# Attention sums of two key blocks issued back to back on TensorE, with eight buffers of exponentials

## The chip, the cores and the metric

The program runs on one core of a Trainium2 chip. A core has a matrix engine (TensorE, PE in the profile), a vector engine (VectorE, DVE), a scalar engine (ScalarE, ACT), GpSimd (POOL), and a queue engine (SyncE, SP) that issues transfers. They run side by side and wait for one another on semaphores. The metric is the device time of the whole program in microseconds (us), median of the runs.

## What is computed

One layer of a language model over 8 sequences of 1024 tokens, 256 channels: a hashed embedding, a latent attention with 16 heads of 16 channels, and a feed-forward part with 8 experts (top 2, capacity 2560) and shared experts. The change touches only the attention:

```python
scores = jnp.einsum('bhqd,bhkd->bhqk', q, k) * scale      # 16 heads, 1024 x 1024
scores = jnp.where(causal[None, None], scores, -jnp.inf)
att = jax.nn.softmax(scores, axis=-1)
y = jnp.einsum('bhqk,bhkd->bhqd', att, v)
```

## The kernel before, in words

`prepare` builds indices and folded weights, `towers` does embedding and attention, `experts` the rest. The change is in `towers`.

A **unit** is 4 heads of one sequence: 32 units, `attend(u, b, q, left)`, q = 0 to 3 within batch b (units with q = 0 or 2 are called even, with q = 1 or 3 odd). Each engine runs the same list of units through `in_order`. Between q = 1 and q = 2 stands `between` (the embedding of the batch after the next, the end of the batch before), after q = 3 stand `back` (output projection) and `front2` (queries, keys and values of a later batch).

A unit has 12 **steps**, numbered 0 to 11 (`STEPS`, `NS`): a step is one block of 128 keys against one half (512) of the queries; steps 0 to 3 belong to the first half, 4 to 11 to the second. Steps 0 to 3 and 8 to 11 are diagonal (`DIAG`): they have 512, 384, 256 and 128 query columns. Steps 4 to 7 have 512. In each step:

- TensorE makes the **scores** of the 4 heads into the PSUM tile `st` (line 645, bf16), in two halves p = 0 and 1 of two heads each;
- ScalarE takes their **exponential** into `prob` in SBUF (line 817), one instruction for two heads; GpSimd zeroes the masked half of a diagonal block (line 894);
- TensorE adds the **sums over values** into `pv` (line 660, fp32): 4 heads side by side, each in 32 columns of the array, which the profile shows as two passes of 4 instructions, "x8" and tile "128*32". The scores use the array as a whole.

In the same step TensorE and VectorE work on the **maxima** of the unit two units ahead: `max_block` (lines 597 and 600) makes 4 blocks of scores per step, 48 in a unit, into `sm`, which has 3 PSUM banks, and VectorE reduces each to its row maximum (line 1007, in order). Block k may start only when the block that last held its bank has been reduced, which is block k - 3 nearly everywhere (`MAX_AFTER`). Blocks 16 to 31, of steps 4 to 7, are 512 wide; the others go 128, 256, 384, 512 in turn. The last two units have no such blocks (`left` < 2). At step 1 the maxima of the next unit are turned (`max_turn`, line 605) and split by VectorE into three bf16 parts (`max_parts`).

VectorE also does, after the 4 reductions of a step, one step of a layer norm beside the attention (`norm_step`): statistics of one tile in steps 0 to 7 of an even unit and the variance in step 8, the scaling of one tile in steps 2 to 9 of an odd unit. 26 of the 30 units with maxima have this; units 0, 1, 26 and 27 have not. In even units with a norm ScalarE computes the root before the exponentials of step 11 (`rsqrt`, two table loads).

The order on TensorE within step s is: scores p = 0, block 4s, scores p = 1, block 4s + 1, **the sums of step s - 1** (in step 0 of an odd unit those of step 11 of the unit before), blocks 4s + 2 and 4s + 3. An odd unit ends with the sums of its own step 11. `prob` has four buffers, two steps' worth: the exponentials of step s wait for the sums of step s - 2 (semaphore `a_pv`). `embT`, `res`, `rot` and `rot_b` are buffers of the embedding and of `front2`.

Of the kernel before, what the change touches and what calls it, by code (L numbers as in the profile page):

```python
# [20 lines left out]
ALU = mybir.AluOpType  # L21
ACT = mybir.ActivationFunctionType
# [7 lines left out]
P = 128  # L30
BANK = 512
# [253 lines left out]
def towers(nc, io, keep):  # L285
    with ExitStack() as ctx:
# [20 lines left out]
        big = sb("big", [P, 4, T])  # L307
        xnT = big[:, 2:4]
        yT_raw = big
        embT = sb("embT", [P, T])  # L310
        y = x2
        yT = sb("yT", [P, KT, T])
        parts = sb("parts", [P, 2, 2, PARTS, BANK], BF16)
        res = sb("res", [P, 2, 2, BANK])
        rot, rot_b = sb("rot", [P, BANK]), sb("rot_b", [P, BANK])
        v_next = sb("v_next", [P, TILES, H, DH])
        v = sb("v", [P, TILES, H * VW + DH])
        qa, ka = sb("qa", [P, UB, UH, T], BF16), sb("ka", [P, UB, UH, T], BF16)
        prob = sb("prob", [P, 4, 2, BANK])
        mx = sb("mx", [P, UH, len(MAX_BLOCKS)])  # L320
        nmax = sb("nmax", [P, UH, TILES])
        m_parts, m_res = sb("m_parts", [UH * TILES, PARTS, P], BF16), sb("m_res", [UH * TILES, P])
# [28 lines left out]
        a_st = Steps(sem("scores"), [f"{n}" for n in range(2 * NS)])  # L351
        a_exp = Steps(sem("exps"), [f"{n}" for n in range(2 * NS)], free=2)
        a_mask = Steps(sem("masked"), [f"{2 * s + p}" for s in DIAG for p in range(2)])
        a_pv = Steps(sem("summed"), [f"{s}" for s in range(NS)], free=2)
        a_out = Steps(sem("sums_kept"), ["0", "1"])

        b_pe = Steps(sem("back_pe"), [f"yt{t}" for t in range(TILES)] + [f"z{n}" for n in range(4)]
# [153 lines left out]
        def _(pe):  # L511
# [107 lines left out]
            def attend(u, b, q, left):  # L619
                pe.wait_ge(m_loaded.sem, m_loaded.by(u))  # L620
                if q == 0:
                    pe.wait_ge(v_moved.sem, v_moved.end(b))

                    if left >= UB:
                        pe.wait_ge(f_act.sem, f_act.end(b + 1))
                    else:
                        pe.wait_ge(b_dve.sem, b_dve.by("a3", b - 1))
                if at_first(u):
                    pe.wait_ge(ones_loaded, 16 * UB)
                if q == 2:  # L630

                    if left >= UB + 2:
                        pe.wait_ge(f_act.sem, f_act.by("h3", b + 2))
                    if not at_first(b):
                        pe.wait_ge(b_act.sem, b_act.end(b - 1))
                        pe.wait_ge(b_dve.sem, b_dve.end(b - 1))

                def scores(s, p):
                    c, j = STEPS[s]
                    off = max(0, P * j - BANK * c)  # L640
                    n = 2 * s + p
                    pe.wait_ge(a_exp.sem, a_exp.by(str(n), u) - 2)
                    for x in range(2):
                        hh = 2 * p + x
                        ins = pe.matmul(st[:, hh, off:BANK], ka[0:AUG + PARTS, q, hh, P * j:P * (j + 1)],  # L645
                                        qa[0:AUG + PARTS, q, hh, BANK * c + off:BANK * (c + 1)], start=True, stop=True)
                    ins.then_inc(a_st.sem, 1)

                def sums(u, q, s):
                    c, j = STEPS[s]  # L650
                    off = max(0, P * j - BANK * c)
                    if j == 0:
                        pe.wait_ge(a_out.sem, a_out.by(str(c), u) - 1)
                    if s in DIAG:
                        pe.wait_ge(a_mask.sem, a_mask.by(str(2 * s + 1), u))
                    else:
                        pe.wait_ge(a_exp.sem, a_exp.by(str(2 * s + 1), u))
                    for x in range(UH):
                        hh = UH * q + x
                        ins = pe.matmul(pv[32 * x:32 * (x + 1), off:BANK], v[:, j, VW * hh:VW * hh + 32],  # L660
                                        prob[:, (2 * s + x // 2) % 4, x % 2, off:BANK],
                                        start=(j == 0), stop=(j == 4 * (c + 1) - 1))
                    ins.then_inc(a_pv.sem, 1)

                if left >= 2:
                    slot = (q + 2) % UB
                    pe.wait_ge(aug_loaded[slot].sem, aug_loaded[slot].by(b + (q + 2) // UB))
                for s in range(NS):
                    blocks = [k for k in range(MAX_PER * s, MAX_PER * (s + 1)) if left >= 2]
                    for p in range(2):  # L670
                        scores(s, p)
                        if s * MAX_PER == TURN_AT and p == 0 and left:
                            if left >= 2:
                                pe.wait_ge(m_dve.sem, m_dve.by(f"m{TURN_AT - 3}", u + 2))
                            max_turn(u + 1)
                        for k in blocks[p:p + 1]:
                            max_block(u + 2, (q + 2) % UB, k)
                    if s:
                        sums(u, q, s - 1)
                    elif q % 2:  # L680
                        sums(u - 1, q - 1, NS - 1)
                    for k in blocks[2:]:
                        max_block(u + 2, (q + 2) % UB, k)
                if q % 2:
                    sums(u, q, NS - 1)

            def back(b, more):
                pe.wait_ge(a_out.sem, a_out.before(UB * b + UB))
# [57 lines left out]
        def _(act):  # L746
# [20 lines left out]
            def front2(b):  # L767
                for k in (0, 2):
                    act.wait_ge(f_pe.sem, f_pe.by(f"x{k}", b))
                    a(xnT[:, k // 2, 0:BANK], st[:, k, :], ACT.Copy).then_inc(f_act.sem, 1)  # L770
                for s in range(4):
                    c, side = divmod(s, 2)

                    act.wait_ge(parts_stored[side].sem, parts_stored[side].by(b, 2 * (s // 2)))
                    act.wait_ge(f_pe.sem, f_pe.by(f"c{s}", b))
                    a(parts[:, side, 0, 0, :], st[:, 3 * s % 4, :], ACT.Copy).then_inc(f_act.sem, 1)
                    act.wait_ge(f_dve.sem, f_dve.by(f"rc{s}", b))
                    a(parts[:, side, 0, 1, :], res[:, s % 2, 0, :], ACT.Copy).then_inc(f_act.sem, 1)  # L778
                    act.wait_ge(f_dve.sem, f_dve.by(f"qe{s}", b))
                    a(parts[:, side, 1, 0, :], rot[:], ACT.Copy).then_inc(f_act.sem, 1)  # L780
                    act.wait_ge(f_dve.sem, f_dve.by(f"re{s}", b))
                    a(parts[:, side, 1, 1, :], res[:, s % 2, 1, :], ACT.Copy).then_inc(f_act.sem, 1)
                act.wait_ge(v_moved.sem, v_moved.before(b))
                for k in range(4):
                    act.wait_ge(f_pe.sem, f_pe.by(f"v{k}", b))
                    a(v_next[:, 2 * k:2 * k + 2].rearrange("p t h d -> p (t h d)"), st[:, k, :], ACT.Copy).then_inc(f_act.sem, 1)
# [8 lines left out]
            def attend(u, b, q, left):  # L795
# [13 lines left out]
                for s, (c, j) in enumerate(STEPS):  # L809
                    if norm and q % 2 == 0 and s == NS - 1:  # L810
                        rsqrt(*norm)
                    off = max(0, P * j - BANK * c)
                    act.wait_ge(a_pv.sem, a_pv.by(str(s), u) - 2)
                    for p in range(2):
                        n = 2 * s + p
                        act.wait_ge(a_st.sem, a_st.by(str(n), u))
                        a(prob[:, n % 4, :, off:BANK], st[:, 2 * p:2 * p + 2, off:BANK], ACT.Exp).then_inc(a_exp.sem, 1)  # L817
                    if s == 0 and q % 2:
                        sums_out(u - 1, q - 1, 1)
                    if s - 1 in LAST_OF:  # L820
                        sums_out(u, q, LAST_OF[s - 1])
# [25 lines left out]
        def _(pool):  # L847
# [32 lines left out]
            def attend(u, b, q, left):  # L880
# [4 lines left out]
                for s in range(NS):  # L885
                    c, j = STEPS[s]
                    if s in DIAG:
                        off = P * j - BANK * c
                        for p in range(2):
                            n = 2 * s + p  # L890
                            alone(pool, a_exp.sem, a_exp.by(str(n), u), waited_pool)
                            at = prob[:, n % 4, :, off:off + P]

                            nc.gpsimd.affine_select(out=at, in_=at, compare_op=ALU.is_ge, fill=0.0, base=0,  # L894
                                                    pattern=[[0, 2], [1, P]], channel_multiplier=-1).then_inc(a_mask.sem, 1)
# [8 lines left out]
        def _(dve):  # L904
# [66 lines left out]
            def front2(b):  # L971
# [3 lines left out]
                for s in range(4):  # L975
# [5 lines left out]
                    dve.wait_ge(f_act.sem, f_act.by(f"hc{s}", b))  # L981
                    tt(res[:, s % 2, 0, :], st[:, bank[0], :], parts[:, side, 0, 0, :], ALU.subtract).then_inc(f_dve.sem, 1)
                    dve.wait_ge(f_pe.sem, f_pe.by(f"e{s}", b))
                    tt(rot[:], st[:, bank[1], :], cos[:, cols], ALU.mult).then_inc(f_dve.sem, 1)
                    dve.wait_ge(f_pe.sem, f_pe.by(f"r{s}", b))
                    tt(rot_b[:], st[:, bank[2], :], sin[:, cols], ALU.mult).then_inc(f_dve.sem, 1)
                    dve.wait_ge(f_dve.sem, f_dve.by(f"t2{s}", b))
                    tt(rot[:], rot[:], rot_b[:], ALU.add).then_inc(f_dve.sem, 1)
                    dve.wait_ge(f_dve.sem, f_dve.by(f"qe{s}", b))
                    dve.wait_ge(f_act.sem, f_act.by(f"he{s}", b))  # L990
                    tt(res[:, s % 2, 1, :], rot[:], parts[:, side, 1, 0, :], ALU.subtract).then_inc(f_dve.sem, 1)
                    dve.wait_ge(f_dve.sem, f_dve.by(f"re{s}", b))
                if at_first(b):
                    move_v(0)
# [967 lines left out]
```

## Time and profile before

| | |
|---|---|
| median of 3 runs | 2446.29 us (2445.76 to 2446.78) |
| the profiled execution | 2450.2 us, its span 2448.5 us |
| PE busy | 2145.0 us, 88% |
| DVE busy | 1512.9 us, 62% |
| ACT busy | 1024.6 us, 42% |
| POOL busy | 647.4 us, 26% |
| largest group | L1007, reductions of the maxima: 1536, 764.0 us |
| scores L645 | 1536 instructions, 377.5 us |
| sums L660 | 3072 instructions, 332.6 us |

The share of busy time is a mean over stages. The attention units lie between 197 and 1573 us of the span (in windows of the trace PE is busy 1293 of the 1378 us from 197 to 1575), the experts behind them. A unit and a step are found in the timeline by the scores: two groups of L645 "x2" to a step. PE's matmuls are pipelined, so the distance from start to start, not the shown duration, is what one costs.

### The profile page before, as it was taken

To read this page: it belongs to the slowest core of one execution; us is meant where nothing else is said; L and a number is where in the kernel's file an instruction comes from. 1 tells how busy PE (TensorE), PEld (TensorE's weight loads), DVE (VectorE), ACT (ScalarE), POOL (GpSimd) and SP (SyncE) were. 2 spreads that over 40 slices of the span, in tenths; PEclk is the share of its full clock that TensorE was granted. 3 is DMA by queue.
4 is the path that set the end of the run, shared out by engine and by line. 5 is a ranking of instruction groups with operands and counts; after the bars stand their busy time and mean duration, and the time that the engine had idled before them with its cause. 6 is when DMAs were issued, how large, how long until landed. Compare 5 with 4: busy or idle time off the path is not lost. (4 is left out here: it accounts for less than half of the span.)

```text
span 2448.5 us, 41562 instructions
## 1 busy us (share of the span) xinstructions
PE 2145.0 (88%) x12805; PEld 1304.4 (53%) x12805; DVE 1512.9 (62%) x3217; ACT 1024.6 (42%) x1517; POOL 647.4 (26%) x959
## 2 busy tenths in 40 slices
PE   5699999999999999999999999859986998999890
PEld 4334453453444444444444444347865887888680
DVE  3577768768767767777777777163223544544463
ACT  1216636636636635645645546611112433433110
POOL 2103213113113113113212111115761101000676
PEclk9769999999999999999999999969998999999995
DMA  3515514514514514425424431144664333332786
GB/s 106 130 30 119 109 55 95 144 49 103 133 55 107 128 47 116 117 49 119 120 55 116 105 77 58 51 156 153 214 217 155 112 120 129 108 102 92 226 252 199
DMA packets 185408, 283.42 MB, mean 116 GB/s; under 512 B 22940, under 2 KB 152604, under 8 KB 178972
## 3 DMA queue, kind: packets, MB, share of 16 engines
q1 hardware_dynamic: 170876, 245.30, 36.3%
q0 software_dynamic: 14336, 35.67, 4.8%
q8 instruction: 103, 1.69, 0.3%
q14 instruction: 93, 0.76, 0.1%
HBM read 145.79 MB, written 135.00 MB: 115 GB/s over the span
## 5 line engine op out<-in xcount | busy, mean ns | idle before, releaser
L1007 DVE TENSOR_REDUCE mx<-sm 128x1 f32<-128x512 f32 (+3 forms) x1536 | 764.0, 549 | 134.6 <-PE sm L600 126.1
L817 ACT ACTIVATE prob<-st 128x1024 f32<-128x1024 f32 (+3 forms) x768 | 582.3, 811 | 369.3 <-PE st L645 368.9
L597 PE MATMUL sm<-ka,qa 96*128 96x512 bf16 (+3 forms) x1536 | 489.3, 347 | 44.5 <-DVE mx L1007 20.3
L894 POOL TENSOR_SCALAR_AFFINE_SELECT prob<-prob 128x256 f32<-128x256 f32 x512 | 207.8, 412 | 812.7 <-ACT prob L817 808.4
L645 PE MATMUL st<-qa,ka 99*128 99x512 bf16 (+3 forms) x1536 | 377.5, 335 | 30.9 <-ACT prob L817 12.5
L597 PEld LDWEIGHTS sm<-ka,qa 96*128 96x128 bf16 x1536 | 147.1, 99 | 420.7 <-DVE mx L1007 304.3
L660 PE MATMUL pv<-prob,v 128*32 128x512 f32 (+3 forms) x3072 | 332.6, 505 | 1.4 <-POOL prob L894 1.0
L600 PE MATMUL sm<-maskb,identb 128*128 128x128 bf16 x1024 | 235.8, 231 | 0.0
L645 PEld LDWEIGHTS st<-qa,ka 99*128 99x128 bf16 x1536 | 129.5, 100 | 138.2 <-ACT prob L817 38.2
L570 PE MATMUL st<-big,w_qk 128*128 128x512 f32 x384 | 170.0, 602 | 7.0 <-DVE big L974 6.5
L877 POOL TENSOR_TENSOR parts<-res,parts 128x512 bf16<-128x512 f32 x64 | 74.0, 1156 | 365.3 <-ACT parts L778 266.0
L1466 POOL DMA_INDIRECT room<-expert_out,idx x128 | 127.3, 994 | 141.3 <-DMA expert_out<-eo 98.5
L1444 POOL DMA_INDIRECT queues<-row,idx x128 | 128.0, 1000 | 58.2 <-issue 35.1
L1713 DVE TENSOR_TENSOR e_sil<-e_sil,gu 128x512 f32<-128x512 f32 x80 | 55.0, 687 | 135.9 <-ACT e_sil L1644 135.2
L1630 ACT ACTIVATE sil<-gu 128x512 f32<-128x512 f32 x64 | 38.0, 597 | 239.2 <-PE gu L1137 239.2
L1137 PE MATMUL gu<-xg_h,we_h 128*128 128x512 f32 x320 | 126.3, 395 | 2.1 <-DVEq L1874 2.1
L1137 PE MATMUL gu<-xs_h,ws_h 128*128 128x512 f32 x256 | 104.6, 409 | 25.6 <-DVE inner L1693 16.0
L570 PEld LDWEIGHTS st<-big,w_qk 128*128 128x128 f32 x384 | 73.0, 193 | 99.4 <-issue 85.1
L1137 PE MATMUL gu<-xg_l,we_h 128*128 128x512 f32 x320 | 125.6, 393 | 0.0
L1137 PE MATMUL gu<-xg_h,we_l 128*128 128x512 f32 x320 | 125.4, 392 | 0.0
L1534 PE MATMUL dn<-wsd,inner 128*128 128x256 f32 x512 | 116.1, 389 | 9.0 <-DVE out_s L1701 9.0
L1644 ACT ACTIVATE e_sil<-gu 128x512 f32<-128x512 f32 x80 | 47.9, 598 | 178.9 <-PE gu L1137 154.4
(198 smaller groups left out, 3191.3 us busy)
## 6 DMA issues: line engine op xcount, KB each, us to landing
qk_parts<-parts SPq DMA_DIRECT2D x64, 384.0 KB, 3.2
ka<-qk_parts SPq DMA_DIRECT2D x192, 128.0 KB, 7.4
queues<-zero SPq DMA_DIRECT2D x32, 640.0 KB, 3.7
xg<-queues SPq DMA_DIRECT2D x40, 512.0 KB, 4.1
expert_out<-eo SPq DMA_DIRECT2D x40, 512.0 KB, 2.9
qa<-qk_parts SPq DMA_DIRECT2D x32, 384.0 KB, 5.4
h_rows<-hx SPq DMA_DIRECT2D x8, 1024.0 KB, 4.4
qa<-qk_parts SPq DMA_DIRECT2D x32, 256.0 KB, 5.6
```

The lines of the kernel that those rows point to most:

```text
L570: ins = pe.matmul(st[:, n % 4, :], keep["w_qk"][:, ct, side, k], xnT[:, ct, BANK * c:BANK * (c + 1)], start=(ct == 0), stop=(ct == KT - 1))
L597: ins = pe.matmul(sm[:, max_bank(k), 0:w], qa[0:AUG, slot, hh, P * i:P * (i + 1)], ka[0:AUG, slot, hh, k0:k0 + w], start=True, stop=not diag)
L600: ins = pe.matmul(sm[:, max_bank(k), w - P:w], identb[:], maskb[:], start=False, stop=True)
L645: ins = pe.matmul(st[:, hh, off:BANK], ka[0:AUG + PARTS, q, hh, P * j:P * (j + 1)], qa[0:AUG + PARTS, q, hh, BANK * c + off:BANK * (c + 1) ...
L660: ins = pe.matmul(pv[32 * x:32 * (x + 1), off:BANK], v[:, j, VW * hh:VW * hh + 32], prob[:, (2 * s + x // 2) % 4, x % 2, off:BANK], start= ...
L817: a(prob[:, n % 4, :, off:BANK], st[:, 2 * p:2 * p + 2, off:BANK], ACT.Exp).then_inc(a_exp.sem, 1)
L894: nc.gpsimd.affine_select(out=at, in_=at, compare_op=ALU.is_ge, fill=0.0, base=0, pattern=[[0, 2], [1, P]], channel_multiplier=-1).then_in ...
L1007: nc.vector.tensor_reduce(mx[:, hh, kk:kk + 1], sm[:, max_bank(k), 0:w], AX.X, ALU.max, negate=True).then_inc(m_dve.sem, 1)
L1137: ins = pe.matmul(out, a, b, start=(ct == n == 0), stop=(ct == contraction - 1 and n == 2))
L1444: nc.gpsimd.indirect_dma_start(out=keep["queue"], out_offset=bass.IndirectOffsetOnAxis(ap=idx[:, t, n:n + 1], axis=0), in_=row[:, k], in_o ...
L1466: nc.gpsimd.indirect_dma_start(out=g_row[:, k, n], out_offset=None, in_=keep["expert_out"], in_offset=bass.IndirectOffsetOnAxis(ap=idx[:, ...
L1534: ins = pe.matmul(dn[:, k, C * q:C * (q + 1)], inner[:, x, ct, P * t:P * (t + 1)], wsd[:, ct], start=(ct == 0), stop=(ct == MS - 1))
```

## The change

The sums are issued in every second step, two steps' sums back to back: in step s = 2, 4, ..., 10 those of s - 2 and s - 1, in step 0 of an odd unit those of steps 10 and 11 of the unit before, and at the end of an odd unit its own steps 10 and 11. So that the exponentials can wait longer, there are eight buffers, four steps' worth: four in `prob`, four in a new tile `late`, in whose memory the front buffers `embT`, `res`, `rot` and `rot_b` now lie as well. The exponentials of step s wait for the sums of step s - 4. In step 2 of the first unit of a batch ScalarE waits for GpSimd's last step of `front2` before it writes `late`.

```diff
-        embT = sb("embT", [P, T])
+        late = sb("late", [P, 4, 2, BANK])
+        embT = late[:, 0].rearrange("p x t -> p (x t)")
+        res, rot, rot_b = late[:, 1:3], late[:, 3, 0], late[:, 3, 1]
...
-        res = sb("res", [P, 2, 2, BANK])
-        rot, rot_b = sb("rot", [P, BANK]), sb("rot_b", [P, BANK])
...
         prob = sb("prob", [P, 4, 2, BANK])
+        prob_of = lambda n: prob[:, n % 8] if n % 8 < 4 else late[:, n % 8 - 4]
...
-        a_pv = Steps(sem("summed"), [f"{s}" for s in range(NS)], free=2)
+        a_pv = Steps(sem("summed"), [f"{s}" for s in range(NS)], free=4)
...
-                    if s:
-                        sums(u, q, s - 1)
-                    elif q % 2:
-                        sums(u - 1, q - 1, NS - 1)
+                    if s % 2 == 0:
+                        for x in range(2):
+                            if s:
+                                sums(u, q, s - 2 + x)
+                            elif q % 2:
+                                sums(u - 1, q - 1, NS - 2 + x)
                     for k in blocks[2:]:
                         max_block(u + 2, (q + 2) % UB, k)
                 if q % 2:
-                    sums(u, q, NS - 1)
+                    for x in range(2):
+                        sums(u, q, NS - 2 + x)
...
-                    act.wait_ge(a_pv.sem, a_pv.by(str(s), u) - 2)
+                    act.wait_ge(a_pv.sem, a_pv.by(str(s), u) - 4)
+                    if q == 0 and s == 2 and left >= UB:
+                        act.wait_ge(f_pool.sem, f_pool.by("le3", b + 1))
```

TensorE before, in steps 6 and 7 of a unit (`sm` are blocks of maxima, `st` scores, `pv` sums):

```order
L645 MATMUL st<-qa,ka 128x512 x2
L597 MATMUL sm<-ka,qa 128x512
L645 MATMUL st<-qa,ka 128x512 x2
L597 MATMUL sm<-ka,qa 128x512
L660 MATMUL pv<-prob,v 32x512 x4
L597 MATMUL sm<-ka,qa 128x512 x2
L645 MATMUL st<-qa,ka 128x512 x2
L597 MATMUL sm<-ka,qa 128x512
L645 MATMUL st<-qa,ka 128x512 x2
L597 MATMUL sm<-ka,qa 128x512
L660 MATMUL pv<-prob,v 32x512 x4
L597 MATMUL sm<-ka,qa 128x512 x2
```

The same two steps on TensorE now (lines from 598 on are one higher than before):

```order
L646 MATMUL st<-qa,ka 128x512 x2
L598 MATMUL sm<-ka,qa 128x512
L646 MATMUL st<-qa,ka 128x512 x2
L598 MATMUL sm<-ka,qa 128x512
L661 MATMUL pv<-prob,v 32x512 x8
L598 MATMUL sm<-ka,qa 128x512 x2
L646 MATMUL st<-qa,ka 128x512 x2
L598 MATMUL sm<-ka,qa 128x512
L646 MATMUL st<-qa,ka 128x512 x2
L598 MATMUL sm<-ka,qa 128x512 x3
```

Eight sums stand between two blocks of maxima in step 6, none in step 7, where five blocks stand with only scores between them.

TensorE now in step 2 of a unit, the first one with sums in an even unit:

```order
L646 MATMUL st<-qa,ka 128x256 x2
L598 MATMUL sm<-ka,qa 128x128
L601 MATMUL sm<-maskb,identb 128x128
L646 MATMUL st<-qa,ka 128x256 x2
L598 MATMUL sm<-ka,qa 128x256
L601 MATMUL sm<-maskb,identb 128x128
L661 MATMUL pv<-prob,v 32x512 x4
L661 MATMUL pv<-prob,v 32x384 x4
L598 MATMUL sm<-ka,qa 128x384
L601 MATMUL sm<-maskb,identb 128x128
```

The sums of step 0 (512 columns) stood in step 1 before; here they stand in step 2 beside those of step 1 (384).

## Rows read from the trace of the kernel before

**Rows 1.** Windows: us, busy us per engine (instructions), granted clock, DMA share, GB/s.

```profile
851.27:880.10 28.83, 27.77 (x211) 11.09 (x211) 25.74 (x62) 18.47 (x25) 6.55 (x16) 1.00 0.35 73
745.10:753.00 7.90, 6.45 (x30) 2.49 (x31) 4.14 (x13) 3.56 (x4) 1.68 (x4) 0.57 1.01 234
```

**Rows 2.** Waits from 197 to 1525 us: who for whom, us, times, longest.

```profile
ACT prob L817 <- PE st L645: 354.0, 305, 10.5
PEld sm L597 <- DVE mx L1007: 273.2, 526, 2.0
```

**Rows 3.** Timeline of PE, steps 6 and 7 of an odd unit: start, us, what.

```profile
866.73 0.60 PE L645 MATMUL st<-qa,ka 99*128 99x512 bf16 x2
867.16 0.38 PE L597 MATMUL sm<-ka,qa 96*128 96x512 bf16 x1
...
867.82 0.38 PE L597 MATMUL sm<-ka,qa 96*128 96x512 bf16 x1
868.13 1.07 PE L660 MATMUL pv<-prob,v 128*32 128x512 f32 x8
869.12 0.61 PE L597 MATMUL sm<-ka,qa 96*128 96x512 bf16 x2
...
872.40 0.60 PE L645 MATMUL st<-qa,ka 99*128 99x512 bf16 x2
```

**Rows 4.** Timeline of PE in another unit: second pass of sums, next block.

```profile
578.78 0.61 PE L660 MATMUL pv<-prob,v 128*32 128x512 f32 x4
579.33 0.39 PE L597 MATMUL sm<-ka,qa 96*128 96x512 bf16 x1
```

**Rows 5.** Timeline of DVE: two reductions behind rows 4, then the unit of rows 3.

```profile
579.75 1.29 DVE L1007 TENSOR_REDUCE mx<-sm 128x1 f32<-128x512 f32 x2
...
861.02 1.67 DVE L1007 TENSOR_REDUCE mx<-sm 128x1 f32<-128x128 f32 x4
862.61 0.40 DVE L951 TENSOR_SCALAR hx<-hx,mv,rstd 128x256 f32<-128x256 f32 x1
862.93 2.48 DVE L1007 TENSOR_REDUCE mx<-sm 128x1 f32<-128x512 f32 x4
865.32 0.40 DVE L951 TENSOR_SCALAR hx<-hx,mv,rstd 128x256 f32<-128x256 f32 x1
```

**Rows 6.** Timeline of PE in the unit of rows 3: steps 0 to 4, 9 to 11.

```profile
851.27 0.60 PE L645 MATMUL st<-qa,ka 99*128 99x512 bf16 x2 [0.71 <-ACT prob L817]
...
856.96 0.34 PE L597 MATMUL sm<-ka,qa 96*128 96x384 bf16 x1 [1.03 <-DVE mx L1007]
...
857.58 0.38 PE L645 MATMUL st<-qa,ka 99*128 99x256 bf16 x2
...
859.69 0.28 PE L645 MATMUL st<-qa,ka 99*128 99x128 bf16 x2
...
860.50 0.64 PE L660 MATMUL pv<-prob,v 128*32 128x256 f32 x8
861.07 0.34 PE L597 MATMUL sm<-ka,qa 96*128 96x384 bf16 x1
...
861.64 0.59 PE L645 MATMUL st<-qa,ka 99*128 99x512 bf16 x2
...
875.16 0.49 PE L645 MATMUL st<-qa,ka 99*128 99x384 bf16 x2
...
877.70 0.38 PE L645 MATMUL st<-qa,ka 99*128 99x256 bf16 x2
...
879.81 0.28 PE L645 MATMUL st<-qa,ka 99*128 99x128 bf16 x2
```

**Rows 7.** Timeline of DVE in step 8 of the even unit before that.

```profile
844.52 1.11 DVE L925 BATCH_NORM_AGGREGATE mv<-stats 128x2 f32<-128x6 f32 x8
```

**Rows 8.** Timeline of ACT in the last unit, which has no maxima.

```profile
1563.35 3.90 ACT L817 ACTIVATE prob<-st 128x1024 f32<-128x1024 f32 x4 [0.39 <-PE st L645]
```

**Rows 9.** Timeline of POOL before the unit that starts at 371 us.

```profile
369.16 1.16 POOL L877 TENSOR_TENSOR parts<-res,parts 128x512 bf16<-128x512 f32 x1 [2.81 <-ACT parts L782]
```

More of the change, by code:

```diff
@@ L660, in sums @@
                         ins = pe.matmul(pv[32 * x:32 * (x + 1), off:BANK], v[:, j, VW * hh:VW * hh + 32],
-                                        prob[:, (2 * s + x // 2) % 4, x % 2, off:BANK],
+                                        prob_of(2 * s + x // 2)[:, x % 2, off:BANK],
                                         start=(j == 0), stop=(j == 4 * (c + 1) - 1))
@@ L779, in front2 @@
                     act.wait_ge(f_dve.sem, f_dve.by(f"qe{s}", b))
-                    a(parts[:, side, 1, 0, :], rot[:], ACT.Copy).then_inc(f_act.sem, 1)
+                    a(parts[:, side, 1, 0, :], rot, ACT.Copy).then_inc(f_act.sem, 1)
                     act.wait_ge(f_dve.sem, f_dve.by(f"re{s}", b))
@@ L816, in attend @@
                         act.wait_ge(a_st.sem, a_st.by(str(n), u))
-                        a(prob[:, n % 4, :, off:BANK], st[:, 2 * p:2 * p + 2, off:BANK], ACT.Exp).then_inc(a_exp.sem, 1)
+                        a(prob_of(n)[:, :, off:BANK], st[:, 2 * p:2 * p + 2, off:BANK], ACT.Exp).then_inc(a_exp.sem, 1)
                     if s == 0 and q % 2:
@@ L891, in attend @@
                             alone(pool, a_exp.sem, a_exp.by(str(n), u), waited_pool)
-                            at = prob[:, n % 4, :, off:off + P]
+                            at = prob_of(n)[:, :, off:off + P]
                             nc.gpsimd.affine_select(out=at, in_=at, compare_op=ALU.is_ge, fill=0.0, base=0,
@@ L983, in front2 @@
                     dve.wait_ge(f_pe.sem, f_pe.by(f"e{s}", b))
-                    tt(rot[:], st[:, bank[1], :], cos[:, cols], ALU.mult).then_inc(f_dve.sem, 1)
+                    tt(rot, st[:, bank[1], :], cos[:, cols], ALU.mult).then_inc(f_dve.sem, 1)
                     dve.wait_ge(f_pe.sem, f_pe.by(f"r{s}", b))
-                    tt(rot_b[:], st[:, bank[2], :], sin[:, cols], ALU.mult).then_inc(f_dve.sem, 1)
+                    tt(rot_b, st[:, bank[2], :], sin[:, cols], ALU.mult).then_inc(f_dve.sem, 1)
                     dve.wait_ge(f_dve.sem, f_dve.by(f"t2{s}", b))
-                    tt(rot[:], rot[:], rot_b[:], ALU.add).then_inc(f_dve.sem, 1)
+                    tt(rot, rot, rot_b, ALU.add).then_inc(f_dve.sem, 1)
                     dve.wait_ge(f_dve.sem, f_dve.by(f"qe{s}", b))
                     dve.wait_ge(f_act.sem, f_act.by(f"he{s}", b))
-                    tt(res[:, s % 2, 1, :], rot[:], parts[:, side, 1, 0, :], ALU.subtract).then_inc(f_dve.sem, 1)
+                    tt(res[:, s % 2, 1, :], rot, parts[:, side, 1, 0, :], ALU.subtract).then_inc(f_dve.sem, 1)
                     dve.wait_ge(f_dve.sem, f_dve.by(f"re{s}", b))
```

## The prediction

> **What bounds the kernel now.** I first look for the stage that the change touches. It is the attention, 32 units. A window over one odd unit shows three engines with little to spare: of its 28.83 us PE is busy 27.77 and DVE 25.74, with the clock granted in full [rows 1]. The list of waits says who waits for whom: weight loads of the blocks of maxima wait 526 times for a reduction of DVE, 273 us in all; the exponentials wait for the scores, 354 us; no row of any size has an exponential that waits for the sums [rows 2]. So the four buffers of exponentials hold nobody up, and ACT has slack. The question is between PE and DVE.
>
> The timeline gives the prices on PE. The scores of one half cost 0.43 us (866.73 to 867.16), and a block of 512 costs 0.22 (867.16 to 867.82 holds one and the other half's scores) [rows 3]. From the last block before the sums to the sums are 0.31 instead of 0.22, so going over to the sums costs 0.09. The second pass of the sums starts 0.55 before the next block [rows 4] while the whole visit takes 0.99 (868.13 to 869.12 [rows 3]), so a pass is 0.45 (0.99 less 0.55 is 0.44) and going back costs another 0.09 to 0.10. One visit of 512 columns is thus 0.09 + 0.90 + 0.09 = 1.08 us, of which 0.18 is the two changes.
>
> On DVE, a reduction of 512 costs 0.60 from start to start, the last one in a row takes 0.69 until it is done, four of a diagonal step (128, 256, 384, 512) cost 1.59, a step of the norm 0.32 [rows 5]. A block is ready for DVE 0.42 after its matmul started (579.33 to 579.75 [rows 4, 5]). A plain step so asks 4 x 0.60 + 0.32 = 2.72 us of DVE; a plain step on PE takes 2.84 (two steps are 872.40 - 866.73 = 5.67 [rows 3]). PE leads by 0.12 us a step. A diagonal step asks 1.91 of DVE, and step 3 takes 861.64 - 859.69 = 1.95 [rows 6]: there DVE sets the pace already.
>
> **What is removed.** There are 384 visits now, one a step, and half as many afterwards. If PE alone set the time, that were 192 x 0.18 = 35 us less. The Trainium skill ("TensorEngine Tiling (Array Packing)", Key Properties) says that a change of the tiling mode drains TensorE, and the trace agrees with 0.09 us each way. By that rule alone the change would give these 35 us.
>
> **What is moved.** The first visit is no longer between every fourth and fifth block; one visit of twice the length stands between blocks 4s + 1 and 4s + 2 of an even step. While it lasts, DVE can live only on blocks already made, and `sm` has three banks. I follow the pair of steps 6 and 7. Block 31, the last of step 7, waits for the reduction of block 28. From its start PE needs 0.22 (block 31), 0.43, 0.22, 0.43 (scores and a block of step 8, scores), 0.22 (block 33), 0.09, four passes 1.80 and 0.09: 3.50 us until the next block. Then 0.42 until DVE may begin, and two reductions 1.20, the norm 0.32 and the third reduction 0.69 until the corresponding block of the next pair is let go: 3.50 + 0.42 + 2.21 = 6.13 us for two steps. Steps 4 to 8 all have this form, with the shorter sums where they apply. I leave the way back from DVE to PE at nothing. Against 5.67 this pair loses **0.46 us**; DVE, busy 5.44 of it, is idle 0.7. In words: the gap between two blocks across the sums grows to 0.22 + 0.09 + 1.80 + 0.09 = 2.20, with 0.42 for the handover 2.62 us, and what three full banks and a norm step give DVE to do is 3 x 0.60 + 0.32 = 2.12. Before, the gap was 1.30 + 0.42 = 1.72, which was covered.
>
> The other pairs, by one rule: an even step gets longer by the sums that it gains; an odd step gets shorter by the visit that it loses, but not below what DVE asks of it.
>
> - Steps 2 and 3: step 2 gains the sums of step 0, 512 columns, +0.90. Step 3 loses the visit for step 2 (0.57 from 860.50 to 861.07 and 0.09 in front [rows 6]) but DVE holds it at 1.91 to 1.95: 0. Step 1, which lost the sums of step 0, gets no shorter either: PE waits 1.03 us for DVE behind them [rows 6], since the turned maxima are split there. **+0.90**.
> - Steps 4 and 5: the double visit holds 256 and 128 columns, some 0.48 (0.57 less 0.09) and half that. The chain is 3.50 - 1.80 + 0.72 + 0.42 + 2.21 = 5.05; now 866.73 - 861.64 = 5.09 [rows 3, 6]. **0**.
> - Steps 6 and 7: **+0.46**.
> - Steps 8 and 9: step 8 gains the sums of step 6, +0.90. Step 9 takes 877.70 - 875.16 = 2.54 [rows 6]; without the visit (1.08) it would be 1.46, DVE holds it at 1.95: -0.59. Odd unit **+0.31**. In an even unit the variance (eight aggregations, 1.11 us [rows 7]) fills DVE in that place, so nothing comes off: **+0.90**.
> - Steps 10 and 11: step 10 gains the sums of step 8, +0.90. In an even unit step 11 ends on ACT, PE waits 0.71 for it [rows 6], and the longer step 10 is taken out of that wait and of the visit that leaves: **0**. In an odd unit step 11 (1.89 before, 1.59 asked by DVE without a norm) loses 0.30, and the sums of step 10 are added at the end, +0.48: **+1.08**.
> - Step 0 of an odd unit gains the sums of step 10: **+0.48**.
>
> Even unit with norm: 0.90 + 0.46 + 0.90 = 2.26. Odd unit with norm: 0.48 + 0.90 + 0.46 + 0.31 + 1.08 = 3.23. There are 13 of each: 29.4 + 42.0 = 71.4 us. The four units with maxima but no norm have DVE floors 0.32 lower: each pair of steps gets back about 0.3 in (2, 3), (4, 5), (6, 7) and (8, 9), so about 1.1 and 2.0, together 6.2. The last two units have no maxima; ACT sets their pace, four exponentials in 3.90 [rows 8]. There the double visit delays the next scores: scores of the second half 0.43, visit 1.98, scores 0.43, about 0.2 to the exponential and its 1.95 make 5.0 for two steps against about 4.3 to 4.8 now; five such pairs in each I take as 2.5 us a unit, 5 in all (bounds 0 and 8).
>
> The exponentials keep their lengths. The wait for GpSimd in step 2 costs nothing: its last subtraction ends at 370.32 [rows 9], and that unit starts at 371.2. The weights for twice as many sums in one visit could show a gap between the two sums; the two passes of one visit follow at 0.45 with fresh weights each [rows 4], so I take none (bounds 0 and 0.09 per visit, +17 us).
>
> **Sum.** 71.4 + 6.2 + 5 = 83 us. The profiled execution took 2450.2, so 2533; it lay 4 above the median, so **2530 us** by the median, 3.4% slower.
>
> **The rivals.** (A) *PE sets the pace, the drained array was the cost*: 2446 - 35 = **2411**. For it: a plain step takes 2.84 and asks 2.72 of DVE, so PE is the last there now. It decides if DVE's backlog outlasts the double visit, that is if it is over 2.62 us; with three banks it is 2.12. A fourth bank would turn it. (B) *Only part of the moved sums counts*, because steps where I let DVE hold the odd step catch up two steps later: the plain pair's 0.46 and half of the rest. 30 x 0.46 + half of (71.4 + 6.2 - 13.8) is 46, and 2 for the last units: **2494**. (C) *The clock*: in 745 to 753, two steps at the start of a unit, the granted clock is 0.57, and the window of 7.9 us just holds them [rows 1]; the same two steps at full clock are 857.58 - 851.27 = 6.31 [rows 6], 1.6 less. PE's new idle time could put more unit starts at half speed, and the four passes of a double visit with them; for the 18 or so units that start at full clock now that is up to +30: **2560**. (D) *The change does not reach the pace*: DVE sets it and the moved sums lie in PE's waits throughout: 2446, no change. Against it: PE waits for DVE only at steps 1 and 2 and in small pieces.
>
> The Trainium skill ("Perfetto Trace Analysis", Identifying Performance Opportunities) says that the same gap, repeated on the engine that should be saturated, can mean too few SBUF or PSUM buffers. By that rule one would look for a full buffer: rows 2 name `sm` and not `prob`, so eight buffers of exponentials are the ones that were not short, and by it nothing of the 83 us comes back.
>
> **Chances and range.** My forecast 0.70, B 0.12, C 0.10, A 0.06, D 0.02. A measurement of this kernel can tell about 0.2%, 5 us. Faster 0.06, same 0.02, slower 0.92. The range 2494 to 2568 takes in the forecast with its unknowns (+17, +3, -5), B's and C's values, and leaves out A and D.
>
> **What would show it.** In the profile after: plain pairs of steps of about 6.1 us (scores of step 6 to scores of step 8) with a DVE wait for PE of 0.5 to 0.7 in each, in the middle of the double visit; one visit of about 1.98 from the first pass to the last with passes still 0.45 apart; step 2 near 3.0 instead of 2.11; in an odd unit 31.6 us from the scores of step 0 to those of step 11 instead of 879.81 - 851.27 = 28.54 [rows 6]; DVE's work unchanged, its idle time in the attention up by about the 83 us. I am wrong if the plain pair stays at or below 5.67, or if the odd steps shrink by the whole 1.08.

## The result and the profile after

The changed kernel takes **2538.86 us** (median of 4 runs, 2531.14 to 2546.64) against 2446.03 before: ratio 1.0381, 95% interval 1.0353 to 1.0409. The forecast was 2530, in a range of 2494 to 2568. The profiled execution took 2535.9, its span 2534.2 us. From the first scores to those of the last step the attention took 1462.3 us instead of 1373.0, 89 us more; the rest of the program is 4 us shorter.

The busy line of the page after says that no engine has more to do:

```profile
PE 2150.5 (85%) x12805; PEld 1321.2 (52%) x12805; DVE 1512.7 (60%) x3217; ACT 1029.5 (41%) x1517; POOL 647.0 (26%) x959
```

DVE's sum is the same to 0.2 us, PE's is 5 us higher by the model of its ends. So the 89 us are waits. The group of the reductions before and after shows it for DVE: the same work, and 80 us more idle time before it (the last two numbers of a row: idle us, and of them for the releaser named):

```profile
L1007 DVE TENSOR_REDUCE mx<-sm 128x1 f32<-128x512 f32 (+3 forms) x1536 | 764.0, 549 | 134.6 <-PE sm L600 126.1
L1013 DVE TENSOR_REDUCE mx<-sm 128x1 f32<-128x512 f32 (+3 forms) x1536 | 763.6, 549 | 214.4 <-PE sm L601 188.9
```

Waits from 195 to 1612 us of the changed kernel, in the form of [rows 2] (lines there are 1 to 6 higher than before):

```profile
PEld sm L598 <- DVE mx L1013: 321.9, 680, 2.3
...
DVE mx L1013 <- PE sm L601: 178.5, 175, 6.2
```

DVE's wait for blocks in the kernel before, in the window of [rows 2]:

```profile
DVE mx L1007 <- PE sm L600: 115.6, 218, 5.8
```

Both directions have grown: weight loads wait for reductions 680 times instead of 526, 322 us instead of 273, and DVE waits for blocks 178.5 us instead of 115.6. Neither engine is ahead; they hand the time to each other.

The window over the unit that answers to the one in [rows 1] (889.41 in this trace) and PE in its steps 6 and 7, which answers to [rows 3]:

```profile
889.41:921.15 31.74, 28.01 (x218) 11.71 (x219) 26.12 (x63) 18.68 (x25) 6.51 (x16) 1.00 0.33 71
```

```profile
906.17 0.60 PE L646 MATMUL st<-qa,ka 99*128 99x512 bf16 x2
906.60 0.38 PE L598 MATMUL sm<-ka,qa 96*128 96x512 bf16 x1
906.82 0.60 PE L646 MATMUL st<-qa,ka 99*128 99x512 bf16 x2
907.25 0.38 PE L598 MATMUL sm<-ka,qa 96*128 96x512 bf16 x1
907.56 1.92 PE L661 MATMUL pv<-prob,v 128*32 128x512 f32 x16
909.42 0.60 PE L598 MATMUL sm<-ka,qa 96*128 96x512 bf16 x2
909.86 0.60 PE L646 MATMUL st<-qa,ka 99*128 99x512 bf16 x2
...
912.12 0.39 PE L598 MATMUL sm<-ka,qa 96*128 96x512 bf16 x1 [0.53 <-DVE mx L1013]
912.34 0.60 PE L646 MATMUL st<-qa,ka 99*128 99x512 bf16 x2
```

DVE beside it, which answers to [rows 5]:

```profile
907.59 0.40 DVE L957 TENSOR_SCALAR hx<-hx,mv,rstd 128x256 f32<-128x256 f32 x1
907.92 1.28 DVE L1013 TENSOR_REDUCE mx<-sm 128x1 f32<-128x512 f32 x2
909.85 1.29 DVE L1013 TENSOR_REDUCE mx<-sm 128x1 f32<-128x512 f32 x2 [0.65 <-PE sm L598]
911.05 0.40 DVE L957 TENSOR_SCALAR hx<-hx,mv,rstd 128x256 f32<-128x256 f32 x1
```

The two steps take 912.34 - 906.17 = 6.17 us, 5.67 before. A "visit" is TensorE's stay at one or more steps' sums; the doubled one ("x16") goes from 907.56 to 909.42. DVE runs out of blocks (907.92 + 1.28 = 909.20) 0.65 us before the next is ready. Then PE, which has eight blocks to make between this visit and the next (two in step 6, four in step 7, two in step 8; the text ahead counts five) with three banks, waits 0.53 us for DVE before the sixth of them (912.12). DVE has 5.44 us to do in a pair and cannot make up what it lost: the pair takes the 5.44 and the idle time, 0.73 us from start to start.

### The profile page after: what moved, and what is told of

Same layout as the page of the kernel before. It is cut to its first block and busy times, and to the rows that moved or that the text cites. A ratio compares the mean times of both kernels' runs of the same rounds, so it can differ in the third digit from the quotient of the medians.

```text
span 2534.2 us, 41567 instructions
## 1 busy us (share of the span) xinstructions
PE 2150.5 (85%) x12805; PEld 1321.2 (52%) x12805; DVE 1512.7 (60%) x3217; ACT 1029.5 (41%) x1517; POOL 647.0 (26%) x959
## 3 DMA queue, kind: packets, MB, share of 16 engines
q8 instruction: 103, 1.69, 0.3%
## 5 line engine op out<-in xcount | busy, mean ns | idle before, releaser
L598 PE MATMUL sm<-ka,qa 96*128 96x512 bf16 (+3 forms) x1536 | 497.6, 350 | 129.4 <-DVE mx L1013 102.9
L823 ACT ACTIVATE prob<-st 128x1024 f32<-128x1024 f32 (+1 forms) x384 | 345.6, 951 | 194.0 <-PE st L646 193.6
L646 PE MATMUL st<-qa,ka 99*128 99x512 bf16 (+3 forms) x1536 | 382.7, 338 | 28.6 <-ACT prob L823 7.4
L823 ACT ACTIVATE late<-st 128x1024 f32<-128x1024 f32 (+2 forms) x384 | 236.9, 665 | 257.8 <-PE st L646 257.3
L900 POOL TENSOR_SCALAR_AFFINE_SELECT prob<-prob 128x256 f32<-128x256 f32 x256 | 104.6, 409 | 663.1 <-ACT prob L823 663.1
L661 PE MATMUL pv<-prob,v 128*32 128x512 f32 (+1 forms) x1536 | 185.7, 604 | 0.0
L883 POOL TENSOR_TENSOR parts<-late,parts 128x512 bf16<-128x512 f32 x64 | 74.0, 1156 | 363.5 <-ACT parts L782 264.5
L900 POOL TENSOR_SCALAR_AFFINE_SELECT late<-late 128x256 f32<-128x256 f32 x256 | 102.5, 412 | 239.9 <-ACT late L823 236.1
L1540 PE MATMUL dn<-wsd,inner 128*128 128x256 f32 x512 | 115.2, 386 | 10.6 <-DVE out_s L1707 10.6
```

Source lines behind the costliest of these rows:

```text
L598: ins = pe.matmul(sm[:, max_bank(k), 0:w], qa[0:AUG, slot, hh, P * i:P * (i + 1)], ka[0:AUG, slot, hh, k0:k0 + w], start=True, stop=not diag)
L823: a(prob_of(n)[:, :, off:BANK], st[:, 2 * p:2 * p + 2, off:BANK], ACT.Exp).then_inc(a_exp.sem, 1)
L1540: ins = pe.matmul(dn[:, k, C * q:C * (q + 1)], inner[:, x, ct, P * t:P * (t + 1)], wsd[:, ct], start=(ct == 0), stop=(ct == MS - 1))
```

## The experiments

### The buffers alone

Is it the new order or the new buffers? This kernel keeps the buffers and takes the order back. In the cuts below, "..." stands for lines left out.

```diff
-                    if s % 2 == 0:
-                        for x in range(2):
-                            if s:
-                                sums(u, q, s - 2 + x)
-                            elif q % 2:
-                                sums(u - 1, q - 1, NS - 2 + x)
+                    if s:
+                        sums(u, q, s - 1)
+                    elif q % 2:
+                        sums(u - 1, q - 1, NS - 1)
...
-                    for x in range(2):
-                        sums(u, q, NS - 2 + x)
+                    sums(u, q, NS - 1)
```

> The sums stand in every step again, one visit each as before; the eight buffers, their place in the front buffers' memory and the waits of the exponentials stay as in the changed kernel. Theory (the doubled visit starves VectorE, the buffers are neither short nor dear): as fast as the kernel before, 2446 us within 5, plain pair of steps 5.67 us. Rival (the shared memory or the longer reuse distance costs something by itself): part of the 93 us stays, over 2455 us.

Measured: 2446.70 us against 2446.82, ratio 1.0001 (0.9986 to 1.0016); the step from scores to scores is 2.84 us in plain steps. The eight buffers, their memory and their waits cost nothing and bring nothing. The whole loss is in the order of the sums.

### One block between the two visits

The lines that take the place of the doubled visit and of the loop over `blocks[2:]`:

```diff
+                    for x in range(2):
+                        if s % 2 == 0:
+                            if s:
+                                sums(u, q, s - 2 + x)
+                            elif q % 2:
+                                sums(u - 1, q - 1, NS - 2 + x)
+                        for k in blocks[2 + x:3 + x]:
+                            max_block(u + 2, (q + 2) % UB, k)
```

> Two steps' sums still stand in every even step, but block 4s + 2 of the maxima stands between them, so that TensorE changes its tiling as often as before the change and no gap between two blocks is longer than one visit. Theory: what costs is that two visits fall into the part of the pair in which VectorE lives on three banks, so one block between them feeds it once more; the 0.18 us for the changes of tiling come back and about as much again is won: 2515 to 2540 us, a little under the changed kernel. Rival (TensorE's own work sets the time, adjacent sums are what is good about the change): 35 us over the changed kernel, about 2574.

Measured: 2544.58 us, ratio 1.0399 (1.0379 to 1.0420). Neither number came: it lies 4.6 us above the range of the theory, and cannot be told from the changed kernel (ratio 1.0381, 1.0353 to 1.0409). The plain pair with a norm step is shorter, as the theory has it, 6.03 instead of 6.17 us:

```profile
910.51 0.60 PE L646 MATMUL st<-qa,ka 99*128 99x512 bf16 x2
...
911.90 1.07 PE L661 MATMUL pv<-prob,v 128*32 128x512 f32 x8
912.90 0.39 PE L598 MATMUL sm<-ka,qa 96*128 96x512 bf16 x1
913.22 1.06 PE L661 MATMUL pv<-prob,v 128*32 128x512 f32 x8
...
916.54 0.38 PE L646 MATMUL st<-qa,ka 99*128 99x512 bf16 x1
```

But the other steps lose what it wins: step 2 is 3.21 instead of 2.97, step 0 of an odd unit 2.79 instead of 2.55, step 10 3.21 instead of 2.97: there PE is the last, and the 0.24 us for going over to the sums and back once more counts in full. Over an undisturbed unit with a norm the two orders come out the same to 0.1 us; in the four without one this order is 0.7 us longer. The rival (2574) is refuted; that adjacency as such were the fault is, too. What costs is that two visits fall into one step.

### Reductions over half of the columns

```diff
-nc.vector.tensor_reduce(mx[:, hh, kk:kk + 1], sm[:, max_bank(k), 0:w], AX.X, ALU.max, negate=True)
+nc.vector.tensor_reduce(mx[:, hh, kk:kk + 1], sm[:, max_bank(k), 0:w // 2], AX.X, ALU.max, negate=True)
```

> The kernel before with every reduction of a block of maxima over the first half of its columns alone, so VectorE has some 0.27 us less for a block of 512; TensorE and ScalarE do the same as before. Theory: plain steps stay at 2.84 us, since TensorE is the last in them, and only the steps held by VectorE (1, 3 and the ends of units) get shorter: some 35 us less, about 2410. Rival (VectorE already sets plain steps before the change): plain steps fall well under 2.84.

Measured: 2403.62 us, ratio 0.9822 (0.9806 to 0.9839). Plain steps stayed at 2.84; step 3 went from 1.95 to 1.69 and step 1 of odd units from 4.19 to 3.76. So PE alone was the last in plain steps before the change, and DVE in those others, as the prediction read it. The rival of this experiment (DVE sets plain steps) is refuted. The same edit in the changed kernel:

> The changed kernel with the same halved reductions. By rival A of the prediction (TensorE's changes of tiling are the cost, VectorE's share is all that hides the gain) the plain pair falls to 5.67 - 0.18 = 5.49 us and the kernel is up to 35 us faster than its partner with single visits. Theory with a second wait: VectorE no longer holds the pair, but with no visit in the odd step TensorE runs it in 1.73 us while ScalarE's exponentials of a step take 1.94, so TensorE now waits for them in the even step: plain pair 5.70 to 5.75, no gain, and the whole still 35 to 50 us slower than its partner, since steps 0, 2 and 10 gain sums that lay in waits before.

Measured: 2467.90 us, ratio 1.0086 (1.0067 to 1.0105), 64 us over its partner, more than forecast. The plain pair is 865.39 - 861.45 = 3.94 and 867.13 - 865.39 = 1.74, together 5.68 us: exactly its partner's 5.68 and just under the 5.70 to 5.75 expected, no gain from the changes of tiling that are left out. By rival A it would have been 5.49. PE and ACT in that pair:

```profile
861.45 0.60 PE L646 MATMUL st<-qa,ka 99*128 99x512 bf16 x2
861.88 0.38 PE L598 MATMUL sm<-ka,qa 96*128 96x512 bf16 x1
862.34 0.60 PE L646 MATMUL st<-qa,ka 99*128 99x512 bf16 x2
862.78 0.38 PE L598 MATMUL sm<-ka,qa 96*128 96x512 bf16 x1
863.10 1.92 PE L661 MATMUL pv<-prob,v 128*32 128x512 f32 x16
```

```profile
860.35 1.94 ACT L823 ACTIVATE prob<-st 128x1024 f32<-128x1024 f32 x2 [0.20 <-PE st L646]
862.17 1.95 ACT L823 ACTIVATE late<-st 128x1024 f32<-128x1024 f32 x2
866.03 1.94 ACT L823 ACTIVATE late<-st 128x1024 f32<-128x1024 f32 x2 [1.91 <-PE st L646]
```

The second half's scores start at 862.34, 0.05 after the exponentials before them end (860.35 + 1.94), and 0.24 later than they would behind the block at 861.88. A step without a visit is too short for ACT, one with two is too long: ACT idles 1.91 us in it. So behind DVE stands a second engine that the even spacing of the visits had kept fed. The granted clock was half for 140 us of this kernel's attention, against 61 in its partner's. In 12 of its 15 odd units with maxima it falls in steps 1 to 2, in none of its partner's; step 2 of one of them (659.27) beside an undisturbed one (583.25):

```profile
659.27:663.87 4.60, 4.60 (x31) 1.64 (x30) 1.13 (x5) 1.12 (x2) 0.81 (x2) 0.63 0.62 98
583.25:586.22 2.97, 2.97 (x30) 1.35 (x29) 1.13 (x5) 1.09 (x2) 0.81 (x2) 1.00 0.83 133
```

That is about 1.6 us in each of the 12, some 19 of the 64 us; no run takes it out here by itself.

### Reductions and exponentials over half of the columns

Both kernels leave out half of the columns of every exponential, which keep a constant 0.5 written once at the start, so what they compute is not the layer; only their times are of use. They have the halved reductions as well, and the first has the sums in every step, as in the kernel with the buffers alone.

```diff
-a(prob_of(n)[:, :, off:BANK], st[:, 2 * p:2 * p + 2, off:BANK], ACT.Exp)
+a(prob_of(n)[:, :, off:(off + BANK) // 2], st[:, 2 * p:2 * p + 2, off:(off + BANK) // 2], ACT.Exp)
```

> One visit in every step (eight buffers), reductions and exponentials both over half of their columns, so that neither VectorE nor ScalarE can hold TensorE in plain steps; the other half of the exponentials keeps a constant written once. TensorE's work is unchanged. Both theories: the plain pair stays at 5.67 us, the whole near 2400 (2385 to 2405).

> The changed order with the same halved reductions and exponentials. If the changes of tiling are a real cost that VectorE and ScalarE only hid: the plain pair is 5.67 - 0.18 = 5.49 us, under its partner's, for the first time in this study; the whole is still some 15 to 35 us over the partner's, since steps 0, 2 and 10 gain sums that lay in waits. If adjacent visits save nothing on TensorE: the plain pair is 5.67 or more even here.

Measured: 2382.59 us (ratio 0.9755, 0.9721 to 0.9790) with single visits, 2.4 us under the range expected, and 2414.09 us (0.9851, 0.9820 to 0.9882) with pairs. Now the plain pair is shorter with double visits, 3.69 + 1.74 = 5.43 us against 5.68:

```profile
846.57 0.60 PE L646 MATMUL st<-qa,ka 99*128 99x512 bf16 x2
...
847.97 1.92 PE L661 MATMUL pv<-prob,v 128*32 128x512 f32 x16
849.82 0.61 PE L598 MATMUL sm<-ka,qa 96*128 96x512 bf16 x2
850.26 0.60 PE L646 MATMUL st<-qa,ka 99*128 99x512 bf16 x2
...
852.00 0.38 PE L646 MATMUL st<-qa,ka 99*128 99x512 bf16 x1
```

The saving on TensorE that rival A rests on is real, 0.25 us a pair. Of the kernels run here it shows only in this one, where neither DVE nor ACT is near, and even here the whole is 31 us slower. Inside the units steps 2 and 10, step 0 of odd units and step 8 of even ones gain sums (+0.86, +0.86, +0.43 and +0.86) that lay partly in waits before; over an undisturbed unit that leaves 0.5 us in most even ones and 0.7 in an odd one, an estimate of some 14 of the 31 us from the starts of the scores. The rest lies in the last two units, the clock and the stretches between units, and no run separates it.

### Only the plain pairs, and all but the first pair

These two ask where the loss sits. Which sums stand in step s is the one line in which these two differ, the plain pairs alone first, the pairs from step 4 on second (negative numbers are those of the unit before; in the first kernel an odd unit ends with the sums of step 11 alone):

```diff
+                    for x in {5: (), 6: (4, 5), 7: (), 8: (6, 7)}.get(s, (s - 1,)):
...
+                    for x in {1: (0,), 2: (1,), 0: (-2, -1)}.get(s, (s - 2, s - 1) if s % 2 == 0 else ()):
```

> Eight buffers, but only the sums of steps 4 and 5 (in step 6) and of 6 and 7 (in step 8) are issued in pairs; all others have their own step as before. Steps 0 to 3 are as before, so no part of TensorE's clock at the start of a unit is in it. Theory (starved VectorE): steps 6 and 7 together 6.2 us instead of 5.67, step 8 longer by 0.87 with nothing taken off step 9, which keeps its own visit; steps 4 and 5 nearly unchanged: 1.3 us a unit, 38 us in all, 2484 us (2474 to 2492). Rival (the plain pairs are cheap and the loss sits at the ends and starts of units): under 2465.

Measured: 2474.41 us, ratio 1.0119 (1.0095 to 1.0143). Steps 6 and 7 take 3.70 + 2.48 = 6.18, steps 8 and 9 of an odd unit 3.61 + 2.54 instead of 2.75 + 2.54; steps 4 and 5 together are 0.13 shorter. From the scores of step 0 to those of step 11 an odd unit takes 29.78 instead of 28.54 us, 1.24 more. 30 units of that are 37 us; the median moved by 28. The clock went the other way: it was at half for 58 us of the attention instead of 75, and 17 us less at half clock can give back up to 8 us. The rival (the plain pairs are cheap, under 2465) is refuted.

> The changed kernel with the sums of steps 0 and 1 back in their old places (steps 1 and 2, one visit each); from step 4 on in pairs. It gives back the 0.86 us of steps 2 and 3 in 26 units and 0.6 in four, 25 us, and keeps a visit in step 1, so that TensorE is as busy before step 2 as before the change. Theory A (only the moved sums count): 2539 - 25 = 2514 us, and the clock still falls in steps 1 to 2 of odd units. Theory B (without the visit in step 1 TensorE idles there long enough for the clock to fall, which makes the doubled visit of step 2 longer): no granted clock under full in steps 1 to 3 of odd units, and another 10 us or so less: 2500 to 2507.

Measured: 2490.96 us, ratio 1.0187 (1.0167 to 1.0208). That is 42 to 48 us under the changed kernel (2533.24 and 2538.86 in two sets of runs), not 25, and also under what theory B gave. Steps 2 and 3 are 2.11 and 1.95 again, which is the 25 us. The rest goes with the clock: at half for 55 us of the attention instead of 113, and under full in no odd unit of the trace. Theory A (2514, the clock still falls in odd units) is refuted in both its signs.

### The clock in odd units

A unit's steps 1 and 2, before (592.38, 596.57) and after (612.94, 617.11); columns as in [rows 1], the last three are granted clock, DMA share and GB/s:

```profile
592.38:596.57 4.19, 3.09 (x23) 0.98 (x22) 3.61 (x13) 2.36 (x4) 1.34 (x4) 1.00 1.05 190
596.57:598.68 2.11, 2.11 (x22) 1.09 (x21) 1.57 (x5) 1.08 (x2) 0.81 (x2) 1.00 0.55 89
```

```profile
612.94:617.11 4.17, 2.10 (x16) 0.82 (x15) 3.59 (x13) 2.02 (x4) 1.22 (x3) 1.00 0.98 173
617.11:621.72 4.61, 4.61 (x31) 1.64 (x30) 1.60 (x5) 1.08 (x2) 0.81 (x2) 0.63 0.54 80
```

Step 1 is as long as before, since DVE holds it, but PE has lost its visit and is busy 2.10 instead of 3.09 us; then the granted clock falls from 2.4 to 1.2 GHz, in the step with the doubled visit (mean 0.63 over it), which takes 4.61 instead of 2.97 us. In 6 of the 15 odd units with maxima the clock falls in steps 1 to 2 of the changed kernel's trace (7 in a second trace), before in none. To test it I gave step 1 a visit back whose sums are thrown away:

```diff
+                    if s == 1 and q % 2:
+                        pe.wait_ge(a_out.sem, a_out.by("0", u) - 1)
+                        pe.wait_ge(a_mask.sem, a_mask.by("1", u))
+                        for x in range(UH):
+                            hh = UH * q + x
+                            pe.matmul(pv[32 * x:32 * (x + 1), 0:BANK], v[:, 0, VW * hh:VW * hh + 32],
+                                      prob_of(x // 2)[:, x % 2, :], start=True, stop=True)
```

> The changed kernel with one more visit, in step 1 of odd units: the four sums of step 0 are made there as well and thrown away (those of step 2 start the sum anew). Every paired visit stays; TensorE has 1.08 us more to do in 15 units, at a place where it waits about 2 us for VectorE. Theory of the clock (TensorE idle in step 1 lets the clock fall before the doubled visit of step 2): no granted clock under full in steps 1 to 3 of odd units, step 2 there at 2.97 us in all of them, and 8 to 15 us less than the changed kernel on the same chip. Theory that the clock has no part: the same as the changed kernel, or up to 16 us more.

> The changed kernel itself, on the same chip as the run with the additional visit, so that the two can be compared: 2539 us within 8.

Measured on the same chip: 2526.73 us with the additional work (ratio 1.0336, 1.0322 to 1.0350), 2533.24 without (1.0366, 1.0348 to 1.0384). The same windows with it; step 2 is 2.97 to 2.98 in all 15 units:

```profile
611.83:615.99 4.16, 3.08 (x23) 0.97 (x22) 3.58 (x13) 2.03 (x4) 1.22 (x3) 1.00 1.01 175
615.99:618.97 2.98, 2.98 (x31) 1.36 (x30) 1.59 (x5) 1.08 (x2) 0.81 (x2) 1.00 0.81 117
```

More work on PE made the kernel 6.5 us faster, a little less than the 8 to 15 expected. The slowest of the five runs with it (2529.4) is under the fastest of the five without (2532.0), but the intervals of the ratios touch at one end, so the size is rough. The clock rows leave no doubt about the cause of the longer step 2.

### Two banks for the maxima

The kernel before, with the blocks of maxima in two banks instead of three:

```diff
-max_bank = lambda k: k % 3 if k < TURN_AT else (2, 0)[k % 2] if k < TURN_AT + 4 else (k - 7) % 3
+max_bank = lambda k: (2, 0)[k % 2]
```

> The kernel before, sums in every step, but the blocks of maxima take turns in two PSUM banks instead of three. Theory of the banks (a gap of 1.72 us across a single visit is covered by three blocks of 0.60 but not by two, 1.20 and the norm's 0.32): plain steps go from 2.84 to about 3.13 us though neither engine has more to do, 2550 to 2580 us in all, with VectorE waiting for TensorE in each step. Rival (banks don't matter, VectorE's and TensorE's totals do): 2446 us.

Measured: 2573.71 us, ratio 1.0524 (1.0501 to 1.0547). Steps 6 and 7 are 3.14 us each instead of 2.84 (941.83 - 938.69 below), where 3.13 was expected. PE, then DVE in them:

```profile
938.69 0.60 PE L644 MATMUL st<-qa,ka 99*128 99x512 bf16 x2
939.42 0.39 PE L596 MATMUL sm<-ka,qa 96*128 96x512 bf16 x1
...
941.83 0.60 PE L644 MATMUL st<-qa,ka 99*128 99x512 bf16 x2
```

```profile
938.67 1.29 DVE L1006 TENSOR_REDUCE mx<-sm 128x1 f32<-128x512 f32 x2 [0.34 <-PE sm L596]
939.88 0.41 DVE L950 TENSOR_SCALAR hx<-hx,mv,rstd 128x256 f32<-128x256 f32 x1
940.20 1.28 DVE L1006 TENSOR_REDUCE mx<-sm 128x1 f32<-128x512 f32 x2
941.81 0.69 DVE L1006 TENSOR_REDUCE mx<-sm 128x1 f32<-128x512 f32 x1 [0.34 <-PE sm L596]
```

With the old order and one bank fewer the same pattern appears: the same instructions on both engines, DVE starved once in each step across the visit, and PE waiting later (the block at 939.42 comes 0.73 us after the scores, 0.43 in [rows 3]). The rival (2446 us) is refuted. What matters is the gap against what the banks hold. No run has a fourth bank, which by the prediction would turn the result.

## Why the prediction held, and what it missed

The terms, read from the starts of the scores in the two traces (units with a norm, undisturbed by the clock):

| steps | forecast | measured |
|---|---|---|
| 2 and 3, with norm | +0.90 | +0.86 |
| 4 and 5 | 0 | +0.02 |
| 6 and 7 | +0.46 | +0.50 |
| 8 and 9, odd / even unit | +0.31 / +0.90 | +0.27 / +0.87 (+0.76 in three of 13) |
| 10 and 11, even unit | 0 | 0.00 |
| 10, 11 and end, odd unit | +1.08 | +1.04 |
| 0, odd unit | +0.48 | +0.43 |

- **The bound.** That PE leads DVE by 0.12 us in plain steps and DVE leads in steps 1 and 3 is shown by the halved reductions, which left the former and shortened the latter.
- **The starved reductions.** Forecast idle time of DVE 0.7 us a pair, measured 0.65; forecast pair 6.13, measured 6.17 (I had left the way back at nothing). The two-bank kernel shows the same rule with another count.
- **The rule for the other pairs** (an even step grows by what it gains, an odd one shrinks down to what DVE asks) held in every line of the table, to 0.05 us.
- **The removed changes of tiling.** 0.18 us a pair was forecast; with both other engines lightened it is 0.25. The doubled visit takes 0.09 + 1.86 = 1.95 us in the changed kernel, forecast 1.98. By the Trainium skill ("TensorEngine Tiling (Array Packing)", Key Properties) a change of the tiling mode drains TensorE. The runs agree in so far as the changes have a price, these 0.25 us a pair, and they show that the price is worth nothing while another engine sets the step. So rival A, right about the work, is refuted for the time by the ratio.
- **The buffers.** As read from [rows 2]: they were not short. By the rule of "Perfetto Trace Analysis", Identifying Performance Opportunities, in the Trainium skill, a repeated gap can mean too few SBUF or PSUM buffers. The runs agree for PSUM as far as they go, where one bank fewer costs 5.2%, and not for SBUF, where four more buffers give a ratio of 1.0001.
- **What was missing: the clock.** The forecast is 8.9 us short of the median. It held the clock as a rival on its own (2560) and nothing of it in the sum. It came in part: odd units, which the sum leaves at full clock, lose it in 6 or 7 of 15 cases at step 2, 1.4 to 2.8 us each and 10.6 us together in the first trace; taking this away gave 6.5 us of the median back. The mechanism I named, idle time at unit starts, was right; I had put it at all units or none. The 1.6 us that I gave it for a unit was misread. The two steps end at 753.48 and not at 753.0, and the unit set against them was an odd one. The even unit at 745.1, and an even unit at full clock:

```profile
745.10:753.48 8.38, 6.93 (x34) 2.79 (x35) 4.22 (x14) 3.56 (x4) 1.68 (x4) 0.59 1.01 230
261.91:267.01 5.10, 4.86 (x33) 1.99 (x34) 3.78 (x12) 3.35 (x4) 1.63 (x4) 1.00 0.89 263
```

Part of that difference is not the clock: in the first of the two PE also waits 1.4 us for DVE in step 0.

- **What was mis-sized: the last two units.** Forecast 2.5 us each with an upper bound of 8 for both, measured 9.1 together. In unit 31 step 6 took 5.00 us instead of 3.31, with the clock at half for 3.4 us in it; the same unit in the kernel with a block between the visits, undisturbed, is 23.99 us instead of 21.14 from its first scores to those of step 11, +2.85. So for that unit the term without the clock was good to 0.4 us. Unit 30 is 4.5 us longer, with the clock at half for 14 us instead of 6; no kernel shows it undisturbed.
- **How near the total came is in part luck.** The two profiled executions differ by 85.7 us, 2.7 more than the forecast, and that is a sum of misses of both signs: units with a norm 69.1 (forecast 71.4), the four without 7.0 (6.2), the last two 9.1 (5), the clock in odd units 10.6 (0), even units about 1 less, the stretches between an odd unit and the next even one 5.5 less and everything outside the attention 3.6 less (0 for all three). No run explains the last two savings.
- **Rival B**, that only part of the moved sums counts, is refuted by the table; **D**, no change, by the ratio.

The loss in steps 2 and 3 and part of the clock's go together: with those two sums in their old places the kernel takes 2491 us.

## What to carry to other kernels

Before other work on a producing engine is gathered into longer stretches, compare the longest stretch without a product, handover included, with what the consumer has in its buffers: here 2.62 us against three banks and a norm step, 2.12. Saving time on the busiest engine pays only as far as the second one is behind, 0.12 us a step here; what is moved into a step counts in full, what is taken out of one may lie in a wait already. And a buffer helps only if it is the one that is waited for: the list of waits names it.

None of the orders tried beats the kernel before. The only faster ones are those with less work; halving the reductions gives 2403.6 us. A softmax does not need the exact maximum, but whether half of the keys gives a safe bound for other data no run here shows.

## What I had not expected of the hardware

Adding 15 visits of four matmuls made the program faster, 2526.7 against 2533.2 us. A stretch of 4.2 us with TensorE busy for 2.1 was followed by a granted clock of 1.2 GHz in 6 of 15 units, one with 3.1 in none. And two visits joined saved 0.25 us a pair, where the two changes of tiling read from the starts alone had given 0.18; where the other 0.07 comes from no run shows.
